# Layer 1 of a four-layer kernel in steps of 512 rows, each item's preparation placed among the experts of the one before

### What is the reference?

```python
def layer1(x, anchor, bank):            # x: (4, 1024, 256); anchor: (4, 256); bank: (4, 77, 256)
    nx = layer_norm(x, ln_gamma, ln_beta)
    q, k, v = nx @ Wq, bank @ Wk, bank @ Wv
    weights = softmax(einsum('bth,bph->btp', q, k) * 256 ** -0.5)
    evidence = einsum('btp,bph->bth', weights, v)
    combined = concatenate([nx, evidence, anchor], -1)          # 768 features
    router_probs = softmax(combined @ router_W + router_b)      # 3 experts
    h = silu(einsum('btc,ecr->bter', combined, e_w1) + e_b1)    # 3 x 512 hidden
    expert_out = einsum('bter,erh->bteh', h, e_w2) + e_b2
    routed = sum(expert_out * router_probs[..., None], axis=-2)
    g = sigmoid(silu(combined @ gate_w1 + gate_b1) @ gate_w2 + gate_b2)
    return x + g * (routed @ out_w + out_b)
x = layer0(x, ...)   # self-attention, cross-attention, MLP
x = layer1(x, cond, ctx)
x = layer2(x, ...)   # the same three, and
x = layer3(x, ...)   # a cross-attention
```

### What does the change do?

Layer 1 becomes a list of tokens too, in steps of 512 rows (two per item). The list puts the preparation of item b+1 (normalization lnA and lnB, transposes T, bank products V, scores S, softmax N, turned probabilities Q, router R) between the gate, expert hidden (G, E) and expert output (O) products of the second step of item b, and the final part of a step (F1, F2, F3) into the step after it. Transposed rows, turned probabilities, gate rows and mixed rows have two buffers. The eight banks of PSUM are split anew: three for hidden tiles (four before), two for expert outputs (four before), and a ring of three for all the rest. The biases e_b2 become three DVE operations per row tile that write the base of the mixed rows (B), gate_b2 and out_b one DVE addition each per two row tiles (F2, F3); the products for them, the turning of the router's probabilities and the prologue product for B2O are gone. Most of layer 1's weights, and layer 2's first ones, are loaded into the space of layer 0's attention (and of what only that used) as soon as its last attention product is done; a few come when layer 0 has ended. Layer 2's cross-attention weights and one bias are waited for where they are used.

```diff
-        HE = BIG[:, 0:8192].rearrange("p (a r n) -> p a r n", a=2, r=RT)
-        PX = BIG[:, 8192:8832].rearrange("p (t n) -> p t n", t=NT)
-        PT = BIG[:, 8832:9856]
-        TG = BIG[:, 9856:10880].rearrange("p (a n) -> p a n", a=2)
-        YG = BIG[:, 10880:11904].rearrange("p (a n) -> p a n", a=2)
-        GT = BIG[:, 12288:14336].rearrange("p (r n) -> p r n", r=KT)
-        ROU = BIG[:, 14336:16384].rearrange("p (t m) -> p t m", t=NT)
-        EW1 = PR[:, 0:6144].rearrange("p (k e m) -> p k e m", k=4, e=E3)
-        GW1 = PR[:, 6144:7680].rearrange("p (k m) -> p k m", k=6)
-        EW1A = W12[:, 0:3072].rearrange("p (k e m) -> p k e m", k=KT, e=E3)
+        EW1 = BIG[:, 0:6144].rearrange("p (k e m) -> p k e m", k=4, e=E3)
+        GW1 = BIG[:, 6144:7680].rearrange("p (k m) -> p k m", k=6)
+        EW1A = BIG[:, 7680:10752].rearrange("p (k e m) -> p k e m", k=KT, e=E3)
+        EW2A, EW2B, EW2C = W[:, 1536:2560], BIG[:, 10752:11264], W[:, 2560:4096]
+        EW2 = [part[:, i * D:(i + 1) * D] for part, n in ((EW2A, 4), (EW2B, 2), (EW2C, 6)) for i in range(n)]
+        GW2 = BIG[:, 11264:11776].rearrange("p (k m) -> p k m", k=KT)
+        OW = BIG[:, 11776:12288].rearrange("p (k m) -> p k m", k=KT)
+        HE = [BIG[:, c:c + 2048].rearrange("p (r n) -> p r n", r=RT) for c in (12288, 14336)]
+        GT = [PR[:, c:c + 1024].rearrange("p (r n) -> p r n", r=KT) for c in (0, 1024)]
+        ROU = [PR[:, c:c + 1024].rearrange("p (t m) -> p t m", t=4) for c in (2048, 3072)]
+        PT = [PR[:, c:c + 1024] for c in (4096, 5120)]
+        PX = PR[:, 6144:6784].rearrange("p (t n) -> p t n", t=NT)
+        TG = PR[:, 6784:7808].rearrange("p (a n) -> p a n", a=2)
+        YG = GB[:, 0:1024].rearrange("p (a n) -> p a n", a=2)
+        B2B = GB[:, 1024:1792].rearrange("p (e m) -> p e m", e=E3)
+        A1L = KV[:, 0:640].rearrange("p (k b n) -> p k b n", k=KT, b=NB)
+        V1L = KV[:, 640:1256].rearrange("p (k b n) -> p k b n", k=KT, b=NB)
         VE = W12[0:NC, 0:1796]
-        EW2 = W[:, 0:3072].rearrange("p (k m) -> p k m", k=E3 * RT)
-        GW2 = W[:, 3072:3584].rearrange("p (k m) -> p k m", k=KT)
-        OW = W[:, 3584:4096].rearrange("p (k m) -> p k m", k=KT)
...
...
-        B2T = KV[:, 360:360 + KT * E3].rearrange("p (k e) -> p k e", k=KT)
-        B2O = KV[0:E3, 368:368 + D]
-        OBB = KV[0:E3, 624:624 + D]
-        GB2 = KV[0:1, 880:880 + D]
-        ONE = KV[0:1, 1136:1136 + P]
-        PTR = OT[0:E3, :]
+        XTS = [XT, W12[:, 2048:4096].rearrange("p (k n) -> p k n", k=KT)]
...
+            out = [(("load", "l1", NB - 1), [("tail", NB * 2 * NG - 1)], 0.0)] if R.l == 0 else []
...
+        def l1_order():
+            out = [("lnA", 0, 0), ("lnA", 0, 1), ("pro",), ("lnB", 0, 0), ("lnB", 0, 1), ("T", 0, 0), ("T", 0, 1), ("V", 0), ("S", 0, 0), ("S", 0, 1),
+                   ("N", 0, 0), ("N", 0, 1), ("Q", 0, 0), ("Q", 0, 1), ("R", 0)]
+            for h in range(NH * NB):
+                b, hf = divmod(h, NH)
+                prior = divmod(h - 1, NH) if h else None
+                n = b + 1 if hf and b + 1 < NB else None
+                def following(*toks):
+                    return list(toks) if n is not None else []
+                def before(*toks):
+                    return list(toks) if prior is not None else []
+                out += following(("lnA", n, 0), ("lnA", n, 1)) + [("G", b, hf)] + following(("lnB", n, 0), ("lnB", n, 1), ("T", n, 0))
+                out += [("E", b, hf, 0)] + following(("T", n, 1)) + before(("F1",) + (prior or ())) + [("B", b, hf), ("E", b, hf, 1)]
+                out += following(("S", n, 0), ("S", n, 1)) + [("O", b, hf, 0)] + before(("F2",) + (prior or ()) + (0,)) + following(("N", n, 0), ("N", n, 1), ("Q", n, 0))
+                out += [("E", b, hf, 2)] + before(("F3",) + (prior or ()) + (0,)) + following(("Q", n, 1)) + before(("F2",) + (prior or ()) + (1,)) + [("O", b, hf, 1)]
+                out += before(("F3",) + (prior or ()) + (1,)) + following(("V", n)) + [("O", b, hf, 2)] + following(("R", n))
+            b, hf = NB - 1, NH - 1
+            return out + [("F1", b, hf), ("F2", b, hf, 0), ("F3", b, hf, 0), ("F2", b, hf, 1), ("F3", b, hf, 1)]
...
+        class Layer1:
...
+            RING = (2, 3, 7)
+            HIDDEN = (4, 5, 6)
+            EXPERT = (0, 1)
...
+            def bank(self, key):
+                return self.RING[self.number[key] % 3]
+            def full(self, key):
+                return self.ring_full[self.number[key] % 3], self.number[key] // 3 + 1
+            def freed(self, key):
+                return self.ring_free[self.number[key] % 3], self.number[key] // 3 + 1
...
+                    elif what == "l1":
+                        sp.wait_ge(*R.full(("tail", NB * 2 * NG - 1)))
+                        sp.dma_start(GW1, rowsview(io[L1 + "gate_w1"])).then_inc(w_in[1], 16)
+                        for e in range(E3):
+                            sp.dma_start(EW1A[:, :, e, :], rowsview(io[L1 + "e_w1"][e, 4 * P:6 * P, :])).then_inc(w_in[1], 16)
+                            sp.dma_start(ANB[:, e * RT:(e + 1) * RT], colview(io[L1 + "e_b1"][e])).then_inc(w_in[1], 16)
+                            sp.dma_start(EW1[:, :, e, :], rowsview(io[L1 + "e_w1"][e, 0:4 * P, :])).then_inc(w_in[1], 16)
+                        sp.dma_start(ANB[:, 12:14], colview(io[L1 + "gate_b1"])).then_inc(w_in[1], 16)
+                        sp.dma_start(RWT, rowsview(io[L1 + "router_W"])).then_inc(w_in[1], 16)
+                        sp.dma_start(RB, bcast(io[L1 + "router_b"])).then_inc(w_in[1], 16)
+                        sp.dma_start(OBB, bcast(io[L1 + "out_b"])).then_inc(w_in[1], 16)
+                        sp.dma_start(GB2B, bcast(io[L1 + "gate_b2"])).then_inc(w_in[1], 16)
+                        sp.dma_start(OW, rowsview(io[L1 + "out_w"])).then_inc(w_in[1], 16)
+                        sp.dma_start(GW2, rowsview(io[L1 + "gate_w2"])).then_inc(w_in[1], 16)
+                        sp.dma_start(EW2A.rearrange("p (k m) -> p k m", k=4), rowsview(io[L1 + "e_w2"][0])).then_inc(w_in[1], 16)
+                        sp.dma_start(EW2B.rearrange("p (k m) -> p k m", k=2), rowsview(io[L1 + "e_w2"][1, 0:2 * P, :])).then_inc(w_late, 16)
+                        sp.dma_start(Wqkv, rowsview(io[L2 + "W_qkv"])).then_inc(w_in[2], 16)
                     elif what == "c" and not R.few:
                         if b:
...
-            sp.dma_start(GB[:, 0:1256], A1d).then_inc(a1_in, 16)
+            sp.dma_start(KV[:, 0:1256], A1d).then_inc(a1_in, 16)
             for e in range(E3):
-                sp.dma_start(EW1[:, :, e, :], rowsview(io[L1 + "e_w1"][e, 0:4 * P, :])).then_inc(w_in[1], 16)
-                sp.dma_start(EW1A[:, :, e, :], rowsview(io[L1 + "e_w1"][e, 4 * P:6 * P, :])).then_inc(w_in[1], 16)
-                sp.dma_start(EW2[:, e * RT:(e + 1) * RT, :], rowsview(io[L1 + "e_w2"][e])).then_inc(w_in[1], 16)
-                sp.dma_start(ANB[:, e * RT:(e + 1) * RT], colview(io[L1 + "e_b1"][e])).then_inc(w_in[1], 16)
-                sp.dma_start(B2T[:, :, e], colview(io[L1 + "e_b2"][e])).then_inc(w_in[1], 16)
-            sp.dma_start(GW1, rowsview(io[L1 + "gate_w1"])).then_inc(w_in[1], 16)
-            sp.dma_start(GW2, rowsview(io[L1 + "gate_w2"])).then_inc(w_in[1], 16)
-            sp.dma_start(OW, rowsview(io[L1 + "out_w"])).then_inc(w_in[1], 16)
-            sp.dma_start(ANB[:, 12:14], colview(io[L1 + "gate_b1"])).then_inc(w_in[1], 16)
-            sp.dma_start(RWT, rowsview(io[L1 + "router_W"])).then_inc(w_in[1], 16)
-            sp.dma_start(RB, bcast(io[L1 + "router_b"])).then_inc(w_in[1], 16)
-            sp.dma_start(OBB, bcast(io[L1 + "out_b"], E3)).then_inc(w_in[1], 16)
-            sp.dma_start(GB2, bcast(io[L1 + "gate_b2"], 1)).then_inc(w_in[1], 16)
+                sp.dma_start(B2B[:, e, :], bcast(io[L1 + "e_b2"][e])).then_inc(b2_in, 16)
+            sp.dma_start(EW2C[:, 0:512].rearrange("p (k m) -> p k m", k=2), rowsview(io[L1 + "e_w2"][1, 2 * P:4 * P, :])).then_inc(w_late, 16)
+            sp.dma_start(EW2C[:, 512:1536].rearrange("p (k m) -> p k m", k=4), rowsview(io[L1 + "e_w2"][2])).then_inc(w_late, 16)
 
             sp.wait_ge(e_fd, 4 * NB)
-            sp.dma_start(Wqkv, rowsview(io[L2 + "W_qkv"])).then_inc(w_in[2], 16)
-            sp.dma_start(Wcq, rowsview(io[L2 + "W_qc"])).then_inc(w_in[2], 16)
-            sp.dma_start(Wco, rowsview(io[L2 + "W_cproj"])).then_inc(w_in[2], 16)
-            sp.dma_start(Wcq3, rowsview(io[L3 + "Wq"])).then_inc(w_in[2], 16)
-            sp.dma_start(Wco3, rowsview(io[L3 + "Wp"])).then_inc(w_in[2], 16)
-            sp.dma_start(BV, bcast(io[L2 + "b_qkv"][2 * D:3 * D])).then_inc(w_in[2], 16)
+            sp.dma_start(BV, bcast(io[L2 + "b_qkv"][2 * D:3 * D])).then_inc(bv_in, 16)
+            sp.dma_start(Wcq, rowsview(io[L2 + "W_qc"])).then_inc(cross_w, 16)
+            sp.dma_start(Wco, rowsview(io[L2 + "W_cproj"])).then_inc(cross_w, 16)
```

(203 more changed lines are left out.)

366 lines of the change are left out of this document (161 added, 205 removed).

### What does the profiler show before the change?

How to read it: one execution, slowest core, us unless ns; L and a number is a source line. 1 busy time by engine, 2 the same in 40 slices (tenths; PEclk the granted TensorE clock), 3 DMA queues, 4 the chain that set the end, 5 groups by cost and what they waited for, 6 DMA issues and landing times.

```text
span 3985.0 us, 49765 instructions
## 1 busy us (share of the span) xinstructions
PE 3486.6 (87%) x20728; PEld 1892.7 (47%) x20728; DVE 1784.5 (45%) x3670; ACT 1386.0 (35%) x1933; POOL 242.6 (6%) x208
## 2 busy tenths in 40 slices
PE   5789989898859898998878889998999989999887
PEld 2555756655646464655412234433445334542464
DVE  4775465433211111212766665466654565551323
ACT  0244435342311212021144435444454445444232
POOL 0100000000000000001000010000100001000010
PEclk7898989898969898999799989899899999998696
DMA  5100000000020000001000000000000000000000
GB/s 173 52 5 1 7 18 7 18 5 14 1 84 0 0 0 1 0 0 57 1 1 1 1 6 3 1 20 9 6 3 14 14 6 1 3 14 14 1 1 11
DMA packets 57344, 57.40 MB, mean 14 GB/s; under 512 B 18452, under 2 KB 51336, under 8 KB 56852
## 3 DMA queue, kind: packets, MB, share of 16 engines
q1 hardware_dynamic: 57116, 54.14, 4.3%
HBM read 46.24 MB, written 7.89 MB: 14 GB/s over the span
## 4 chain that ended last, share of the span: by engine, by line
PE 75%; ACT 13%; DVE 8%; issue 2%; SPq 1%; DMA 1%; POOL 0%; DVEq 0%; ACTq 0%
PE ps L814 69%; ACT big L1701 10%; PE ps L980 2%; ACT probs L1743 2%; DVE row_max_cross L1564 1%; PE ps L1100 1%; DVE max_halves L1424 1%; DVE big L1570 1%; PE ps L971 1%; ACT L1701 1%; PE ps L960 1%; DVE bn_stats L1476 0%; DVE xn_tok L1489 0%; DMA big<-in_L_xcond_bss_kv 0%; DVE bn_stats L1455 0%
## 5 line engine op out<-in xcount | busy, mean ns | idle before, releaser
L1701 ACT ACTIVATE big<-ps 128x1024 f32<-128x1024 f32 x640 | 655.9, 1025 | 1035.7 <-PE ps L814 1034.6
L814 PE MATMUL ps<-big 32*128 32x512 f32 (+1 forms) x5632 | 864.7, 636 | 153.8 <-ACT big L1701 116.3
L1424 DVE TENSOR_REDUCE max_halves<-ps 128x1 f32<-128x512 f32 x1024 | 655.3, 686 | 453.4 <-PE ps L814 452.4
L814 PEld LDWEIGHTS ps<-big 32*128 32x128 f32 x5632 | 323.8, 195 | 638.8 <-ACT big L1701 515.3
L814 PE MATMUL ps<-big,probs 128*32 128x512 f32 x2560 | 365.0, 644 | 0.0
L814 PE MATMUL ps<-weights_mlp,big 128*128 128x256 f32 (+1 forms) x1088 | 243.4, 380 | 6.9 <-ACT big L1680 4.4
L814 PE MATMUL ps<-k_v_cross,big 32*128 32x77 f32 x3072 | 146.4, 342 | 112.5 <-DVE row_max_cross L1564 63.4
L814 PE MATMUL ps<-x_T,weights_mlp 128*128 128x256 f32 x1024 | 232.9, 386 | 3.0 <-ACT x_T L1718 3.0
L1743 ACT ACTIVATE probs<-ps 77x512 f32<-77x512 f32 x384 | 197.3, 592 | 96.4 <-PE ps L814 96.3
L1461 DVE TENSOR_TENSOR x_tok<-ps,x_tok 128x512 f32<-128x512 f32 x112 | 77.5, 692 | 342.2 <-PE ps L814 342.0
L814 PEld LDWEIGHTS ps<-weights_mlp,big 128*128 128x128 f32 (+1 forms) x1088 | 207.6, 199 | 43.9 <-issue 11.6
(11 more groups left out here) (217 smaller groups left out, 3284.2 us busy)
## 6 DMA issues: line engine op xcount, KB each, us to landing
weights_mlp<-in_L_xcond_mlp_W SPq DMA_DIRECT2D x5, 1024.0 KB, 5.4
weights_mlp<-in_L_xcond_W_mlp SPq DMA_DIRECT2D x5, 1024.0 KB, 5.3
x_tok<-in_x SPq DMA_DIRECT2D x4, 1024.0 KB, 9.8
out_y<-x_tok SPq DMA_DIRECT2D x8, 512.0 KB, 2.9
probs<-in_L_xcond_e_w SPq DMA_DIRECT2D x3, 1024.0 KB
gates_biases<-mod_rows SPq DMA_DIRECT2D x20, 128.0 KB, 5.1
big<-in_L_xcond_adaLN_W SPq DMA_DIRECT2D x1, 2304.0 KB
kc_groups<-big SPq DMA_DIRECT2D x3, 616.0 KB, 4.0
```

What stands on the lines that cost most here:

```text
L814: return pe.matmul(out, lhsT, rhs, start=first, stop=last)
L1424: dve.tensor_reduce(NMP[:, e, j, s // NH, s % NH:s % NH + 1], PS[:, bank, :], AX.X, ALU.max, negate=True).then_inc(R.frees(key), 1)
L1701: act.activation(PB[:, score % 2, 2 * half:2 * half + 2, :], PS[:, 0:2, :], ACT.Exp, scale=SCALE).then_inc(R.ex, 1)
```

### What were the times without the change?

| | before |
|---|---|
| median of 3 timed runs | 3999.25 us (3990.29 to 3999.54) |
| the profiled execution | 3986.81 us, span 3985.0 us |
| TensorE (PE) busy | 3486.6 us, 87% |
| VectorE (DVE), ScalarE (ACT), GpSimd (POOL) busy | 45%, 35%, 6% |
| mean granted clock of TensorE | 0.905 |
| last addition of layer 0 | ends at 1098.2 us |
| first transpose of layer 2 | starts at 1881.1 us |
| granted clock, 1200 to 1300 us and 1300 to 1400 us | 1.00 and 0.90 |
| one addition of an expert's 128x256 tile on DVE (L1653, L1656) | 484 ns |
| one DVE operation of the final gating, 128x512 (L1664, L1667) | 0.69 us |
| one table load of ACT | 1283 ns |

### What did the forecast say?

TensorE was taken to bound layer 1; savings of 28.7 + 6 + 24 + 15 + 8 + 8 + 40 + 4, about 134 us, less 17 us of new waits, gave 3882 us, 8 times in 10 between 3848 and 3922 us.

### Faster or slower?

The changed kernel takes 3821.4 us (median of 4 runs, 3816.6 to 3822.3), the kernel before 3997.2 us beside it (3990.3 to 3999.5). The profiled execution took 3816.6 us, that of the kernel before 3986.8 us.

What follows compares the result with a forecast made beforehand.

Steps and rivals of the forecast that it cites:

- the price of a wait: Layer 1's entry, seams and exit: each TensorE wait removed was counted as saving its own length, such as 28.7 us.
- The waits: Layer 1's entry, item seams and exit: TensorE waits shrink or go, saving 28.7 + 6 + 24 + 15 + 8 + 8 us.
- 17 us of new ones: Layer 1's eight steps: about 2 us of new waits each, from close transposes, two expert output banks and ScalarE table changes.
- The wait for weights: Entry of layer 1: TensorE's 28.7 us wait goes, with the weights loaded during layer 0's last cross-attention and MLP.
- The waits for normalized rows: Layer 1's items: three of four waits go, 24 us; the prologue's products cover the first normalization, about 6 us more.
- at the softmax: Layer 1's items: three of the four waits for the softmax go, saving 15 us.
- at the exit: End of layer 1: of the 15.5 us wait for layer 2's weights and first rows, 8 us are saved.
- The bias products: Layer 1: 64 bias products of 256 columns leave TensorE at 0.62 us each, saving 40 us; VectorE gets the additions.
- the turning of the router's probabilities: Layer 1: the turned router probabilities leave TensorE, saving about 4 us.

### Why the forecast had the direction and missed the size

The forecast was 117 us less, and 176 us were measured. The cause of the gain is what it said: TensorE bounds layer 1, its waits at the seams went, and the bias products went. Layer 1, from layer 0's last product to layer 2's first transpose, fell from 783.7 to 624.0 us, so 159.7 us of the gain lie there: 81.1 us of TensorE's idle time and 78.6 us of its busy time. The forecast had nearly the first and about half of the second. The step that failed is the price of a wait: it was taken as the wait's length, and the half-clock stretches in which the products behind it run were put at nothing. The bias products were priced too low beside it.

**The waits: right, and a little too careful.** It counted about 90 us of waits as gone and set 17 us of new ones against them, 73 us net; 81.1 us were measured. The wait for weights, 28.7 us, left one of 4.2 us at the same place. With the loads put back behind layer 0, layer 1 took 23.2 us longer, 21.8 of them as that wait. The waits for normalized rows fell from 30.7 to 0.7 us, at the softmax from 19.9 to 6.4 us, at the exit from 15.5 to 8.5 us. These four fell by 75.0 us, of which the forecast had counted 82. That 17 us would be lost to two output banks, table loads and the one order of work was the weak term. Without VectorE's bias additions, 57.2 us of its time, layer 1 was 7.5 us shorter: most of that work is hidden. From the second item's first transposes to the last expert products TensorE waited 6.7 us in all. What the two output banks and the table loads cost by themselves was not tested.

**The bias products: right mechanism, term too small.** It took 0.62 us for each of 64, 40 us, from where one ended and the next products began. Without them alone the kernel before took 53 us less (47 to 59), and its layer 1 47.6 us less, 0.74 us each. The mistake was to read only the bias product's own distance. Its neighbours were slower too: four ordinary instructions held TensorE for 1.06 us beside it and for 0.87 us without it. That makes 0.81 us each, 52 us in all; the run shows 4 us less, as in it the clock stayed low longer behind the softmax's wait (11.6 us of products at 0.50 in one such stretch, for 8.4 with them). The cost of a thing between products has to be read from the distance of the whole pattern. These products had 1 and 3 rows of weights, and their weight loads took 182 ns in the mean, those with 128 rows 189 ns. The Trainium skill, "TensorE: Matmul & The Clock Gate", section "LDWEIGHTS (loading the stationary operand)", says that a weight load's time goes by the columns and not by the rows; this trace agrees. Why the neighbours are slower was not tested.

**The clock: missing altogether, and the largest error.** The forecast priced each wait at its length. TensorE's granted clock has two levels in these traces, 2.4 GHz (1.00) and 1.2 GHz (0.50). In the kernel before the granted clock fell from 1.00 to 0.50 during the 8.0 us wait for normalized rows and again around the 5.0 us wait for the softmax, and it stayed low for a while after work had begun again: the first four instructions of a hidden tile took 3.41 us, and 1.88 us a few microseconds later. An item's mean clock was 0.94 (0.96 in the last); in the changed kernel it is 1.00 from the second item on. By rows of one item, against the same work at full clock, the transposes lost 1.0 us (3.67 against 2.69), the bank products 0.6 (6.76 against 6.18), the turned softmax rows 0.9 (1.99 against 1.10), the router products 1.6 (3.58 against 1.95) and the first hidden tile 1.5 (4.11 us to the next one against 2.58), 5.6 us together, 22 us in four items.

The changed kernel still loses 5 us of this kind, in its first item (transposes 3.88, bank products 6.84, router products 3.55, first hidden tile 4.33 us), so 17 us are the change's. The low stretches themselves say much the same: from the first transpose of layer 1 on, TensorE was busy for 51.6 us at half clock before and for 11.8 us after, and half of the difference is 20 us. The 78.6 us of busy time are then 52 us of bias products, about 4 of the turning of the router's probabilities, 17 to 20 of the clock, 1.9 of the bias product in the prologue (the layer's products ahead of its first item), and a few more, in which are transposes that followed the normalization at its pace and now find their rows ready (2.69 for 2.08 us an item).

Two runs show the mechanism directly. With filler products, whose results are overwritten, in the two waits the kernel before took 19 us less (13 to 25) while doing more work, and its layer 1 took 12.0 us less in the profile; the clock still fell once per item there, so this is a part of the effect. And with the preparation put in one piece again in the changed kernel, layer 1 took 39.4 us more, of which 17.7 us were waits and 21.7 us the same products running longer, at a clock of 0.94 (four instructions behind a seam 3.76 us for 1.88). The Trainium skill, "TensorE: Matmul & The Clock Gate", section "HAM oscillation — how this bites in real kernels", describes this: a wait between products throttles TensorE, so that the next ones start slow, and the loss is half of the throttled time in which they run. By that rule, the trace agrees: the four instructions behind the wait took 3.41 us for 1.88, so 45% of their time was lost.

In sum, 43 us are missing in the forecast within layer 1, the distance from 117 to 159.7 us: 8 us from the waits, 12 us from the bias products (52 for 40), 17 us or a little more from the clock, and the last 6 us or less from the prologue's bias product, the transposes and what was not told apart.

**What stays open.** 10.5 us in the profiles and 16 us in the timed runs lie outside layer 1, where both kernels have the same products, with the exception of the loads moved. Timing the changed kernel again gave the same ratio (0.9563). But the kernel before took 3997.2, 3995.1 and 3983.8 us in three sets of runs, and the changed kernel was timed beside the first two only, so these 16 us are hardly more than what the kernel before moves by itself. In the profiles the part behind layer 1 took 2097 to 2110 us in eight executions with the same TensorE instructions, longer the longer the clock stood at 0.50 in it (387 us in the shortest, 418 us in the longest), and the difference is busy time of TensorE (1860.0 and 1872.8 us). So the length there goes with the clock, and why its low stretches add up differently was not found; that the change shortens this part is not shown.

### What carries over to other kernels?

A wait of several microseconds in front of a busy TensorE is worth more than its length: look at the granted clock in small windows behind each wait, and add what the first products behind it take more than their like later on. Here that was a third of the waits' own length (5.6 us for 15.9 in an item), and when waits were put back into the changed kernel, as much as the waits; removing them gave it back, and filling them with products a part of it (12 of 22 us). Price small products by the distance of the whole pattern with and without them, and work moved to an engine that is mostly idle at nothing but what stands next to a wait of TensorE.

### What did the runs show of the hardware that was not expected?

A product with 1 or 3 rows of weights and 256 columns in float32 costs 0.81 us between full ones, while two full ones with 128 rows cost 0.87 us. Work added to waits shortened the kernel: 47 more products, 13 to 25 us less. And the clock can fall even behind waits that add up to little. With fillers, waits of 0.7 and 1.1 us around the router were still followed by a slice at 0.70 (1525 to 1530 us of that kernel), and in the changed kernel's first item waits of 1.5, 0.8 and 0.7 us by a stretch at 0.50 (from 1133.4 us); from its second item on, with waits of up to 1.4 us, the clock stayed at 1.00 until the wait at the exit.
